# Inverse norms of queries and keys in the first attention: a power of -0.5 on GpSimd in place of a bit shift and three Newton rounds on VectorE

## What was changed

`a_nw` leaves VectorE. The clamp at 1e-24, which was part of `a_ss`, and the inverse root are done by three chained instructions on GpSimd, of 128x48 numbers each: a maximum, a power with the constant -0.5 as second operand, and the product with the scales of the logits. `a_ss` keeps only its reduction. In the plan of GpSimd the new pieces stand after `a_ln.1` (image 0) and after `a_ln.2` (images 1 and 2). In the plan of VectorE `a_qn` stands where it stood, so that for image 0 it comes directly behind `a_xn.1`, and for image 1 behind `weights_3`.

```diff
 PLAN_DVE = """
-a_st.0 a_xn.0 pads_a.0 lscale_min.0 a_st.1 a_st.2 weights_1.0 a_ss.0 a_xn.1 a_nw.0 a_qn.0 weights_2.0 a_r1.0 a_lo.0 pads_a.1
-a_xn.2 a_ss.1 weights_3.0 a_nw.1 a_qn.1 a_mx0.0 ...
+a_st.0 a_xn.0 pads_a.0 lscale_min.0 a_st.1 a_st.2 weights_1.0 a_ss.0 a_xn.1 a_qn.0 weights_2.0 a_r1.0 a_lo.0 pads_a.1 a_xn.2
+a_ss.1 weights_3.0 a_qn.1 a_mx0.0 ...
 PLAN_POOL = """
-late.0 a_ln.0 pool_pads.0 a_ln.1 a_ln.2 a_ln2.0 ...
+late.0 a_ln.0 pool_pads.0 a_ln.1 a_nw.0 a_ln.2 a_nw.1 a_nw.2 a_ln2.0 ...
...
+            def a_nw(i):                      # GpSimd
+
+                pool.wait_ge(*at("a_ss", i))
+                if i == 0:
+                    pool.wait_ge(sem("tables"), 1)
+                s, y = ss[:, i % 2], rn[:, i % 2]
+                own.link(g.tensor_scalar(s, s, 1e-24, None, ALU.max))
+                own.link(g.tensor_tensor(y, s, neghalf[:, 0:1].to_broadcast([P, TILES * 2 * HEADS]), ALU.pow))
+                g.tensor_tensor(y, y, lscale[:].rearrange("p a t h -> p (a t h)"), ALU.mult).then_inc(sem("a_rn"), 1)
...
             def a_ss(i):                      # VectorE
...
-                own.link(v.tensor_reduce(s, sq[:].rearrange("p x t (h n) -> p (x t h) n", n=HD), AX.X, ALU.add))
-                own.link(v.tensor_scalar(s, s, 1e-24, None, ALU.max))
-                v.tensor_scalar(rn[:, i % 2].bitcast(I32), s.bitcast(I32), -0.5, MAGIC, ALU.mult, ALU.add).then_inc(sem("a_ss"), 1)
+                v.tensor_reduce(s, sq[:].rearrange("p x t (h n) -> p (x t h) n", n=HD), AX.X, ALU.add).then_inc(sem("a_ss"), 1)
...
-            def a_nw(i):                      # VectorE
-
-                dve.wait_ge(*at("a_ss", i))
-                if i == 0:
-                    dve.wait_ge(sem("tables"), 1)
-                s, y = ss[:, i % 2], rn[:, i % 2]
-                for _ in range(3):
-                    own.link(v.tensor_tensor(nt[:], y, y, ALU.mult))
-                    own.link(v.scalar_tensor_tensor(nt[:], nt[:], -0.5, s, ALU.mult, ALU.mult))
-                    own.link(v.scalar_tensor_tensor(y, nt[:], 1.5, y, ALU.add, ALU.mult))
-                v.tensor_tensor(y, y, lscale[:].rearrange("p a t h -> p (a t h)"), ALU.mult).then_inc(sem("a_rn"), 1)
```

More of the change, by code:

```diff
@@ L79 @@
 VCOLS = VLEAD + TILES * HEADS * SW + SW
-MAGIC = 1597463007.0
 BANK = 512
@@ L111 @@
 PLAN_DVE = """
-a_st.0 a_xn.0 pads_a.0 lscale_min.0 a_st.1 a_st.2 weights_1.0 a_ss.0 a_xn.1 a_nw.0 a_qn.0 weights_2.0 a_r1.0 a_lo.0 pads_a.1
-a_xn.2 a_ss.1 weights_3.0 a_nw.1 a_qn.1 a_mx0.0 a_mx1.0 a_nx.0 a_r1.1 a_lo.1 pads_a.2 bias_8.0 a_q2.0 a_ss.2 a_nw.2 a_qn.2 a_pb0.0
-a_pb1.0 a_mx0.1 a_mx1.1 a_nx.1 a_r1.2 a_q2.1 a_on.0 a_lo.2 a_x1.0 a_x2n.0 a_pb0.1 a_mx0.2 a_pb1.1 a_mx1.2 a_nx.2 a_q2.2 a_on.1
-a_pb0.2 a_pb1.2 a_x1.1 a_on.2 a_x2n.1 a_gm.0 a_x1.2 a_x2n.2 a_gm.1 a_gm.2 gx1.2 gr1.2 clip.0 clip.1 clip.2 qs1.2 gm2.0 gm2.1 gm2.2
@@ L116 @@
[L116 to L119, removed]
@@ L120 @@
-c_pr.0 c_xn3.1 c_mx4.2 c_gs.1 c_gt.0 c_mx5.2 c_nx.2 c_ym0.0 c_q2c.2 c_ym1.0 c_pr.1 c_on.2 c_gt.1 c_ym0.1 c_x3.2 c_xn3.2 c_ym1.1
-c_gs.2 c_pr.2 c_gt.2 c_ym0.2 c_ym1.2
+a_st.0 a_xn.0 pads_a.0 lscale_min.0 a_st.1 a_st.2 weights_1.0 a_ss.0 a_xn.1 a_qn.0 weights_2.0 a_r1.0 a_lo.0 pads_a.1 a_xn.2
+a_ss.1 weights_3.0 a_qn.1 a_mx0.0 a_mx1.0 a_nx.0 a_r1.1 a_lo.1 pads_a.2 bias_8.0 a_q2.0 a_ss.2 a_qn.2 a_pb0.0 a_pb1.0 a_mx0.1
+a_mx1.1 a_nx.1 a_r1.2 a_q2.1 a_on.0 a_lo.2 a_x1.0 a_x2n.0 a_pb0.1 a_mx0.2 a_pb1.1 a_mx1.2 a_nx.2 a_q2.2 a_on.1 a_pb0.2 a_pb1.2
@@ new lines @@
+a_x1.1 a_on.2 a_x2n.1 a_gm.0 a_x1.2 a_x2n.2 a_gm.1 a_gm.2 gx1.2 gr1.2 clip.0 clip.1 clip.2 qs1.2 gm2.0 gm2.1 gm2.2 gx2.2 gr2.2
+clip2.0 qs2.2 x2.0 c_st.0 clip2.1 clip2.2 x2.1 c_xn.0 c_st.1 c_xn.1 x2.2 c_st.2 c_qr.0 c_ql.0 c_xn.2 c_cs.0 c_cn.0 c_qr.1 c_ql.1
+c_hat.0 c_cs.1 c_cn.1 c_cs.2 c_cn.2 c_hat.1 c_w0.0 c_hat.2 c_w1.0 c_qr.2 c_w2.0 c_ql.2 c_w0.1 c_w1.1 c_w2.1 c_kr.0 c_kl.0 c_w0.2
+c_w1.2 c_w2.2 c_mx0.0 c_mx1.0 c_kr.1 c_mx2.0 c_kl.1 c_mx3.0 c_mx4.0 c_mx5.0 c_nx.0 c_mx0.1 c_mx1.1 c_mx2.1 c_q2c.0 c_mx3.1
@@ L122 @@
+c_mx4.1 c_mx5.1 c_nx.1 c_on.0 c_kr.2 c_q2c.1 c_kl.2 c_x3.0 c_xn3.0 c_mx0.2 c_on.1 c_gs.0 c_mx1.2 c_mx2.2 c_mx3.2 c_x3.1 c_pr.0
+c_xn3.1 c_mx4.2 c_gs.1 c_gt.0 c_mx5.2 c_nx.2 c_ym0.0 c_q2c.2 c_ym1.0 c_pr.1 c_on.2 c_gt.1 c_ym0.1 c_x3.2 c_xn3.2 c_ym1.1 c_gs.2
+c_pr.2 c_gt.2 c_ym0.2 c_ym1.2
 """
 PLAN_POOL = """
-late.0 a_ln.0 pool_pads.0 a_ln.1 a_ln.2 a_ln2.0 bias_split.0 repad.0 repad.1 a_ln2.1 bias_split.1 a_ln2.2 bias_split.2 c_ln.0
-repad.2 c_xz.0 c_ln.1 c_sh.0 c_ln.2 c_cr.0 c_sh.1 c_sh.2 c_cr.1 c_xz.1 c_cr.2 c_xz.2 c_ln3.0 c_ln3.1 c_rank.0 c_rank.1 c_ln3.2
@@ L127 @@
-c_rank.2
+late.0 a_ln.0 pool_pads.0 a_ln.1 a_nw.0 a_ln.2 a_nw.1 a_nw.2 a_ln2.0 bias_split.0 repad.0 repad.1 a_ln2.1 bias_split.1 a_ln2.2
+bias_split.2 c_ln.0 repad.2 c_xz.0 c_ln.1 c_sh.0 c_ln.2 c_cr.0 c_sh.1 c_sh.2 c_cr.1 c_xz.1 c_cr.2 c_xz.2 c_ln3.0 c_ln3.1
+c_rank.0 c_rank.1 c_ln3.2 c_rank.2
 """
@@ L217, in build_program @@
         rn = sb("rn", [P, 2, TILES * 2 * HEADS])
-        nt = sb("nt", [P, TILES * 2 * HEADS])
         stacks = sb("stacks", [P, IMAGES, 2, TILES * HEADS, STACK], BF16)
@@ L609, in c_rank @@
                 g.tensor_scalar(gn[:], gn[:], 1e-9, None, ALU.add).then_inc(sem("c_gn"), 1)
-            run(dict(a_ln=a_ln, repad=repad, a_ln2=a_ln2, c_ln=c_ln, c_xz=c_xz, c_sh=c_sh, c_cr=c_cr,
+            run(dict(a_ln=a_ln, a_nw=a_nw, repad=repad, a_ln2=a_ln2, c_ln=c_ln, c_xz=c_xz, c_sh=c_sh, c_cr=c_cr,
                      c_ln3=c_ln3, c_rank=c_rank, pool_pads=pool_pads, late=late, bias_split=bias_split), PLAN_POOL)
@@ L1039, in cols_of @@
                 return slice(C * n, C * n + C)
-            pieces = dict(a_st=a_st, a_xn=a_xn, a_x2n=a_x2n, c_xn3=c_xn3, a_ss=a_ss, a_nw=a_nw, a_qn=a_qn, a_r1=a_r1, a_lo=a_lo, a_nx=a_nx, a_q2=a_q2, pads_a=pads_a, c_qr=c_qr, c_ql=c_ql, c_kr=c_kr, c_kl=c_kl, c_nx=c_nx, a_on=a_on, a_x1=a_x1, a_gm=a_gm, gx1=gx1, gr1=gr1, qs1=qs1, clip=clip,
+            pieces = dict(a_st=a_st, a_xn=a_xn, a_x2n=a_x2n, c_xn3=c_xn3, a_ss=a_ss, a_qn=a_qn, a_r1=a_r1, a_lo=a_lo, a_nx=a_nx, a_q2=a_q2, pads_a=pads_a, c_qr=c_qr, c_ql=c_ql, c_kr=c_kr, c_kl=c_kl, c_nx=c_nx, a_on=a_on, a_x1=a_x1, a_gm=a_gm, gx1=gx1, gr1=gr1, qs1=qs1, clip=clip,
                           gm2=gm2, gx2=gx2, gr2=gr2, qs2=qs2, clip2=clip2, x2=x2, c_st=c_st, c_xn=c_xn, c_cs=c_cs, c_cn=c_cn, c_hat=c_hat,
```

## The computation

```python
x = x + _L0_conv_ref(_ln_c(x), ...)          # the attention with the change
t = t + _L0_ffn_ref(_ln_t(t), ...)           # quantized MLP
x = x + _L1_conv_ref(_ln_c(x), ...)          # attention with sampled keys
t = t + _L1_ffn_ref(_ln_t(t), ...)           # four experts
...
# in _L0_conv_ref, 12 heads of 8 numbers:
qn = q / jnp.maximum(jnp.linalg.norm(q, axis=-1, keepdims=True), 1e-12)
kn = k / jnp.maximum(jnp.linalg.norm(k, axis=-1, keepdims=True), 1e-12)
scale = jnp.exp(jnp.minimum(logit_scale, math.log(100.0)))
attn = jnp.einsum('whid,whjd->whij', qn, kn) * scale + bias
```

## Where the time went without the edit

| | before |
|---|---|
| median of 3 runs | 257.29 us (257.19 to 258.01) |
| span of the profiled execution, slowest core | 255.8 us |
| spans of the 8 cores | 249.8 to 255.8 us |
| VectorE busy | 130.5 us (51%) |
| TensorE busy (matmul) | 173.3 us (68%) |
| ScalarE busy | 106.5 us (42%) |
| GpSimd busy | 48.5 us (19%) |
| VectorE busy in 10 to 40 us | 7.3, 6.1 and 7.7 us of each 10 |
| GpSimd busy in 10 to 50 us | 1.4, 0, 0 and 0 us of each 10 |
| granted TensorE clock in 10 to 50 us | 1.00, 1.00, 0.94 and 0.50 of full speed |

### Profiler output for the unedited kernel

The page is one execution under the profiler, slowest core; times in us unless marked ns, Lnnn a source line. Parts: engine busy times, 40 slices in busy tenths (PEclk is TensorE's granted clock), DMA queues, the critical chain, the costliest instruction groups (busy, mean ns, idle before and its releaser), DMA issues.

```text
span 255.8 us, 4375 instructions; the slowest of 8 cores (249.8 to 255.8 us)
## 1 busy us (share of the span) xinstructions
PE 173.3 (68%) x1688; PEld 121.0 (47%) x1688; DVE 130.5 (51%) x348; ACT 106.5 (42%) x177; POOL 48.5 (19%) x124
## 2 busy tenths in 40 slices
PE   0756875676756565697855254275667999899984
PEld 0335454563534353596832223132234477657964
DVE  5578477619565424724383242859055176524221
ACT  2345577272222341235041304020746955575460
POOL 8700000008059400512200000000001005040140
PEclk9999995555577759689995757587599999999999
DMA  4855300000000000000595949000000000000000
GB/s 92 198 140 128 139 4 3 3 0 0 5 3 1 1 0 0 0 3 0 148 254 146 261 131 253 9 3 0 0 3 1 3 1 0 3 15 3 15 0 17
DMA packets 10132, 12.68 MB, mean 50 GB/s; under 512 B 3568, under 2 KB 6016, under 8 KB 10112
## 3 DMA queue, kind: packets, MB, share of 16 engines
q1 hardware_dynamic: 9536, 12.14, 18.1%
q10 hardware_dynamic: 576, 0.27, 0.5%
HBM read 11.51 MB, written 0.90 MB: 48 GB/s over the span
## 4 chain that ended last, share of the span: by engine, by line
PE 41%; DVE 19%; ACT 11%; DMA 9%; issue 9%; SPq 6%; POOL 4%; DVEq 0%; ACTq 0%; POOLq 0%
PE ps L1347 33%; PE ps L1420 5%; DVE nmax_c L951 5%; DMA hat_scratch<-hat 4%; DMA hidden<-hat_scratch 3%; ACT prob L1294 3%; SPq L448 3%; DMA keep<-in_keep 2%; ACT stacks_t L1160 2%; DVE hx L787 2%; PE ps L1355 2%; SPq L445 1%; DVE nmax_a L769 1%; SPq L408 1%; POOL rstd_a L504 1%
## 5 line engine op out<-in xcount | busy, mean ns | idle before, releaser
L1347 PE MATMUL ps<-stacks_t 64*64 64x64 bf16 (+1 forms) x432 | 21.2, 258 | 20.5 <-DVE nmax_c L951 9.1
L951 DVE TENSOR_REDUCE nmax_c<-ps 128x4 f32<-128x1024 f32 x18 | 21.4, 1220 | 16.4 <-PE ps L1347 16.4
L1420 PE MATMUL ps<-identb,stacks 128*128 128x128 bf16 x216 | 21.0, 269 | 12.4 <-DVE stacks L762 3.4
L1420 PEld LDWEIGHTS ps<-identb,stacks 128*128 128x128 bf16 x216 | 17.6, 123 | 17.4 <-issue 7.9
L1347 PEld LDWEIGHTS ps<-stacks_t 64*64 64x64 bf16 (+1 forms) x432 | 9.4, 129 | 33.9 <-DVE nmax_c L951 11.2
L1294 ACT ACTIVATE prob<-ps 128x1024 f32<-128x1024 f32 x18 | 17.4, 1029 | 5.9 <-PE ps L1347 5.9
L503 POOL TENSOR_SCALAR veps_c<-mv_c 128x2 f32<-128x2 f32 x6 | 1.4, 232 | 94.9 <-DVE mv_c L629 94.8
L1347 PE MATMUL ps<-we,hidden 128*128 128x96 f32 x144 | 18.7, 279 | 0.0
L1347 PE MATMUL ps<-turned_x,we 128*128 128x256 f32 x72 | 18.4, 391 | 0.2 <-ACT hidden L1327 0.2
L1347 PEld LDWEIGHTS ps<-we,hidden 128*128 128x128 f32 x144 | 17.1, 191 | 1.7 <-issue 1.7
L1347 PE MATMUL ps<-wprod,xnz 128*32 128x256 f32 x72 | 10.8, 630 | 10.2 <-issue 5.5
(11 more groups left out here) (237 smaller groups left out, 341.9 us busy)
## 6 DMA issues: line engine op xcount, KB each, us to landing
hx<-hat_scratch SPq DMA_DIRECT2D x6, 256.0 KB, 5.9
prob<-hat_scratch SPq DMA_DIRECT2D x6, 256.0 KB, 4.9
y<-hat_scratch SPq DMA_DIRECT2D x6, 256.0 KB, 6.0
hidden<-hat_scratch SPq DMA_DIRECT2D x6, 256.0 KB, 6.0
we<-in_we SPq DMA_DIRECT2D x1, 768.0 KB, 5.9
hy<-hat_scratch SPq DMA_DIRECT2D x3, 256.0 KB, 4.9
we<-in_we SPq DMA_DIRECT2D x1, 576.0 KB, 6.0
hat_scratch<-hat SPq DMA_DIRECT2D x6, 96.0 KB, 4.5
```

Source lines behind the costliest of these rows:

```text
L951: v.tensor_reduce(dst, src, AX.X, ALU.max, negate=True).then_inc(sem("c_mx"), 1)
L1347: return m.matmul(o, l, r, start=start, stop=stop)
L1420: ins = m.transpose(psb[:, t, cols(p)], two, identb[:])
```

## On the chip

The kernel now needs 4.6% more time.

| | before | after |
|---|---|---|
| median | 257.25 us (257.19 to 258.01) | 269.52 us (269.20 to 270.61) |
| ratio after to before | | 1.0462, 95% interval 1.0422 to 1.0501 |
| span of the profiled execution, slowest core | 255.8 us | 268.8 us |
| VectorE busy | 130.5 us | 122.5 us |
| GpSimd busy | 48.5 us | 75.1 us |

The change makes the kernel about 12 us slower. VectorE lost 8 us of work and GpSimd got 26.6 us. Nearly all of what GpSimd got, 24.1 us, is one instruction, the power, as the costliest groups of the page of after show (line engine op, out<-in, count | busy, mean ns of one | idle before, releaser).

What follows compares the result with a forecast made beforehand. VectorE was taken to bound the first attention from squares to scores. Three powers of about 5 us in place of 9.9 us, 3p - 7.7 us, gave +7 us and 264 us; 8 times in 10 between 254 and 284 us.

Steps and rivals of the forecast that it cites:

- VectorE bounds this stretch and waits for the result: First attention, squares to scores: chain of waits runs through VectorE's Newton rounds; with little else planned, it waits for GpSimd's power.
- Direction: Whole kernel: slower by over 0.3% chance 0.60, within 0.3% 0.10, faster by over 0.3% 0.30.
- The length of the power, p, about 5 us: GpSimd power of 48 numbers: estimated between 0.8 us (all fixed) and 12.0 us (all growing with the count).
- A sum of 3p - 7.7 us: Three images in first attention: GpSimd work replaces 9.9 us; breaks even at p = 2.6 us, +7 us nearly all on path.
- The hand-over, maximum and product beside the power, 0.75 us per image: GpSimd in first attention: hand-over and two cheap operations around the power, estimated from 0.22 us each, next 0.08 us later.
- The other way, a gain of 3 us if the power were short: Pipelined loop, 0.49 us mostly start-up, p about 1.2 us: kernel gains 3 of 4 us, 254.3 us; faster had chance 0.30.

## Review

### Why the prediction was right or wrong

The main cause: the power of -0.5 on GpSimd takes 8.03 us for 48 numbers per partition, and VectorE waits for it with nothing else to do in its plan, 25.3 us in all three images. With the power replaced by a product of the same size, and all else moved as in the change, the kernel took 256.9 us beside 257.75 us of the kernel before; with the power it takes 269.5 us beside 257.3. With the power for only 24 of the 48 numbers it took 262.0 us beside 258.8.

- **VectorE bounds this stretch and waits for the result.** Right for a delay: it appears in full in the start of the product of queries and keys, 5.5 us for image 0. Not right for a gain, as the last but one point shows.
- **Direction.** Slower was forecast, at 264 us within 254 to 284, and 269.5 us was measured. The size of the loss was 7 us in the forecast and 12.3 us in the measurement.
- **The length of the power, p, about 5 us.** This is the step that failed. From the power of two numbers (0.71 us) the prediction had bounds of 0.8 and 12 us, and set p at 5 us because a power would be many dependent steps per number and two numbers would hardly fill a loop. No run shows such steps or a loop. Measured are 0.72, 4.18 and 8.03 us for 2, 24 and 48 numbers, which lie nearly on one line of 0.40 us and 0.159 us for each number: nearly two thirds of the 0.49 us that two numbers cost over an addition grow with the count (2 x 0.159 = 0.32).
- **A sum of 3p - 7.7 us (three powers in place of three sets of Newton rounds), nearly all on the path.** Wrong in its second half. With p = 8.03 us the sum is 16.4 us, and at the end of the first attention 11.65 us were left of it. With the power for one image alone that end moved by 5.1 us for image 0, 0.3 us for image 1 and 5.2 us for image 2. The wait of image 1 falls into gaps of 2.31, 1.09 and 0.74 us in which VectorE had waited for TensorE before. This error and the one in p had opposite signs, and it is luck that together they made the miss smaller.
- **The hand-over, maximum and product beside the power, 0.75 us per image.** Close: 0.92 us were measured for image 0.
- **The other way, a gain of 3 us if the power were short (254.3 us with p at 1.2 us).** Wrong. With an operation of about 0.28 us in place of the power the kernel gained only 0.35%, 0.9 us. The scores of image 0 stand in TensorE's order behind a matmul that needs the bias table from its trip through HBM. Before, TensorE came to that matmul at 24.21 us without a wait; with queries and keys scaled 2.9 us earlier it waited 1.73 us for the table and started at 24.04 us.
- **Not foreseen: a small loss after the attention.** Of the 12.7 us by which the mean span of the eight cores grew in the profiles, 12.1 us were lost by the end of the first attention. On the slowest core the stretch from the end of the quantized MLP to the end of the convolution took 22.6 us instead of 19.9 us, at a mean granted TensorE clock of 0.80 and 0.83 instead of 0.98 and 1.00, and the kernel with the power for image 1 alone, only 0.3 us late at the end of the attention, had it too (22.6 us) and was 1.3% (3.3 us) slower in all. But three of the eight cores of the changed kernel took 19.7 to 19.9 us, as before, and in the kernel with a product in place of the power, where nothing is late, the stretch took between 19.7 and 22.7 us. What decides the clock there stays open; the mean over the cores grew by 1.0 us, from 20.0 to 21.0 us.

The Trainium skill (GPSIMD Engine Reference, section 3.1, Elementwise — side-by-side cycle accounting) gives about 2.6 cycles at 1.2 GHz for an element of a two-input addition. By that figure 48 elements take an estimated 0.1 us on top of the fixed cost; the traces agree for a product, which took 0.23 us for 24 numbers and 0.28 us for 48, and not for the power, whose 0.159 us per number would be about 190 such cycles.

### What to carry to other kernels

Before work is moved to an idle engine, measure the operation there at the size that it will have: one known size gives no slope, and here the 0.7 us of two numbers did not tell the 0.159 us that each further one costs. An idle engine is no gain if the busy one has to wait for its answer at once; what counts is the time from the last input to the first use, 2.9 us for the twelve small VectorE instructions (image 2) and 8.9 us for three GpSimd ones. And look behind the first use: a gap that follows it covers part of a delay, and a second input of the next step, here a table that arrives at 24 us, can take all the gain of an earlier one.

### What the runs showed of the hardware

- The same GpSimd instruction form, two inputs with one of them repeated, took 0.28 us as a product and 8.03 us as a power of 128x48 numbers; the power took 4.18 us for 128x24 and 0.72 us for 128x2.
- The three sizes lie nearly on one line: 0.40 us and 0.159 us for each number of a partition (4.2 us for 24).
- The convolution, with the same instructions in the same order, ran at a mean granted clock of 0.98 to 1.00 on the slowest core before and of 0.80 to 0.83 on the slowest core after. On different cores of one execution of the changed kernel the stretch took 19.7 to 22.6 us. In windows of 1 us away from a change of level the clock was 0.50 or 1.00.
